# The shift of a softmax exponent: a row of the score matmul, or the bias column of the exponential

## The edit

The exponential gets the column `shift` as its bias, and the score matmuls read 48 rows instead of 49. The transfers of ones into the keys' rows 48 and 112 and of shifts into the queries' rows 48 and 112, the VectorE operation that spread the shift over 256 columns in bf16, and two semaphores are gone. The shift itself is now f32 and no longer rounded to bf16. ScalarE waits for it once, before its first key part.

```diff
-SHIFT_ROWS = [first + HEAD_ROWS for first in SIDES]
...
-        shift_bf = sb("shift_bf", [P, T], BF16)
...
-        side_rows, shift_row = (sem(n) for n in ("side_rows", "shift_row"))
...
-            for r in SHIFT_ROWS:
-                sp.dma_start(k_res[r:r + 1, :, :], ones_row[:, 0:SB, 0:NPAIR * T]).then_inc(side_rows, 16)
...
-            sp.wait_ge(shift_made, 1)
-            for r in SHIFT_ROWS:
-                sp.dma_start(q_st[r:r + 1, :, :].rearrange("r b (c t) -> r (b c) t", t=T),
-                             shift_bf[r:r + 1, :].unsqueeze(1).to_broadcast([1, QBUF * NPAIR, T]))\
-                  .then_inc(shift_row, 16)
...
             def shifts():
-                steps.done(dve.scalar_tensor_tensor(shift[:, :], flags[:, 0:1], -float(HD), flags[:, 1:2], ALU.mult,
-                                                    ALU.mult))
+                dve.scalar_tensor_tensor(shift[:, :], flags[:, 0:1], -float(HD), flags[:, 1:2], ALU.mult, ALU.mult)\
+                   .then_inc(shift_made, 1)
+                dve.wait_ge(shift_made, 1)
...
-                dve.tensor_scalar(shift_bf[:, :], zero[:, :].to_broadcast([P, T]), shift[:, :], None, ALU.add)\
-                   .then_inc(shift_made, 1)
+                steps.wait()
...
             guess_first(0)
+            act.wait_ge(shift_made, 1)
             act.wait_ge(scales_ready, 1)
...
                     act.activation(e_sb[:, i % EPAIRS, :].rearrange("p (a x) -> p a x", a=2),
-                                   sc[:, 2 * (i % 2):2 * (i % 2) + 2, :], ACT.Exp)\
+                                   sc[:, 2 * (i % 2):2 * (i % 2) + 2, :], ACT.Exp, bias=shift[:, :])\
                        .then_inc(exp_done, 1)
...
-                    if s == 0:
-                        pe.wait_ge(shift_row, 32)
-                        pe.wait_ge(side_rows, 32)
...
-                        rows_e = slice(first, first + HEAD_ROWS + 1)
+                        rows_e = slice(first, first + HEAD_ROWS)
```

More of the change, by code:

```diff
@@ L1829, in shifts @@
             def shifts():
-                steps.done(dve.scalar_tensor_tensor(shift[:, :], flags[:, 0:1], -float(HD), flags[:, 1:2], ALU.mult,
-                                                    ALU.mult))
+                dve.scalar_tensor_tensor(shift[:, :], flags[:, 0:1], -float(HD), flags[:, 1:2], ALU.mult, ALU.mult)\
+                   .then_inc(shift_made, 1)
+                dve.wait_ge(shift_made, 1)
                 dve.scalar_tensor_tensor(wk_col[:, :], col["lnc"], INV_SQRT_E, col["lnd"], ALU.mult, ALU.mult)\
                    .then_inc(scales_ready, 1)
-                steps.wait()
                 steps.done(dve.tensor_scalar(flags[:, 2:3], shift[:, :], -0.5 * SPREAD_MAX, None, ALU.is_lt))
```

## The computation

```python
def step(carry, i):
    qcur, prev, attn, cw, temp, done = carry
    qp = qcur @ lq_w.T + lq_b
    kp = k_full @ lk_w.T + lk_b
    vp = v_full @ lv_w.T + lv_b
    sq = _ln(qp, lnc_w)
    sk = _ln(kp, lnd_w)
    tscale = jnp.where(temp > 0, jax.lax.rsqrt(temp), jnp.float32(1.0))
    sq = sq * tscale
    scores = jnp.einsum('bhqd,bhkd->bhqk', sq, sk) * inv_sqrt_e
    ...
    probs = jax.nn.softmax(scores, axis=-1)
    out = jnp.einsum('bhqk,bhkd->bhqd', probs, vp)
    ...
    qcur_n = jnp.where(upd, qcur + iter_out, qcur)
```

## Where the time went without the edit

| What | Value |
|---|---|
| time, median of 3 runs | 195.41 us (195.0 to 197.08) |
| the profiled execution's own time | 198.09 us |
| span of its slowest core | 196.4 us |
| spans of its 8 cores | 187.3 to 196.4 us |
| TensorE busy | 168.5 us (86%) |
| ScalarE busy | 135.0 us (69%) |
| VectorE busy | 124.7 us (64%) |
| GpSimd busy | 59.7 us (30%) |

### One profiled run, no edit

One profiled execution on the slowest core, in us unless ns is written; L12 is line 12 of the kernel. 1 busy time (PEld: TensorE's weight loads), 2 busy tenths in 40 slices (PEclk: granted clock), 3 DMA queues, 4 the chain that ended last, 5 costly groups with the idle time before them and its releaser, 6 DMA issues.

```text
span 196.4 us, 4539 instructions; the slowest of 8 cores (187.3 to 196.4 us)
## 1 busy us (share of the span) xinstructions
PE 168.5 (86%) x1684; PEld 66.7 (34%) x1684; DVE 124.7 (64%) x421; ACT 135.0 (69%) x189; POOL 59.7 (30%) x98
## 2 busy tenths in 40 slices
PE   8919972689976799999999999999999999999810
PEld 8817422122222223333333324243333443233310
DVE  5765999983544538467578979665947543552550
ACT  2223341148878489999999878889897969998500
POOL 2700044603345434246416613252533120000000
PEclk9985995765899579999999999999999999999995
DMA  5875006963059866933662893233151504200000
GB/s 119 251 243 157 0 0 181 204 179 80 2 163 163 232 91 202 204 80 97 191 157 44 225 178 82 83 82 114 49 157 31 141 0 127 37 0 16 15 0 15
DMA packets 33687, 21.56 MB, mean 110 GB/s; under 512 B 2539, under 2 KB 33067, under 8 KB 33658
## 3 DMA queue, kind: packets, MB, share of 16 engines
q1 hardware_dynamic: 33226, 20.68, 42.2%
q10 hardware_dynamic: 432, 0.53, 1.2%
HBM read 12.39 MB, written 8.78 MB: 108 GB/s over the span
## 4 chain that ended last, share of the span: by engine, by line
PE 58%; DMA 13%; DVE 9%; issue 6%; ACT 4%; POOL 3%; SPq 3%; ACTq 0%; DVEq 0%; POOLq 0%
PE f_po L2345 26%; PE f_sc L2345 18%; PE f_px L2345 7%; DMA f_q_st<-f_q_scr 5%; DMA f_e_sb<-in_x 5%; PE f_px L2427 4%; ACT f_e_sb L2327 3%; DMA f_q_scr<-f_tp 3%; PE f_px L2384 3%; SPq L1689 1%; SPq L1705 1%; DVE f_q_rest L1980 1%; POOL f_tpk L2166 1%; DVE f_k_rest L1881 1%; DVE f_qk L1848 1%
## 5 line engine op out<-in xcount | busy, mean ns | idle before, releaser
L2327 ACT ACTIVATE f_e_sb<-f_sc 128x1024 f32<-128x1024 f32 x120 | 115.8, 1028 | 21.0 <-PE f_sc L2345 20.5
L2345 PE MATMUL f_sc<-f_q_st,f_k_res 49*128 49x256 bf16 x480 | 49.0, 285 | 6.5 <-DMA f_q_st<-f_q_scr 4.8
L2345 PE MATMUL f_po<-f_e_sb,f_v_low 128*32 128x256 f32 x480 | 39.5, 403 | 0.0
L2345 PE MATMUL f_po<-f_e_sb,f_v_res 128*16 128x256 f32 x480 | 38.8, 398 | 0.2 <-ACT f_e_sb L2327 0.2
L2345 PEld LDWEIGHTS f_sc<-f_q_st,f_k_res 49*128 49x128 bf16 x480 | 14.0, 95 | 52.5 <-ACT f_e_sb L2327 24.2
L1901 DVE COPY f_o_t<-f_po 128x256 f32<-128x256 f32 x30 | 12.7, 424 | 15.1 <-PE f_po L2345 14.4
L2158 POOL TENSOR_TENSOR f_q_n<-f_qk,f_yy 128x256 f32<-128x256 f32 x7 | 5.8, 825 | 39.7 <-DVE f_yy L1761 39.7
L2164 POOL TENSOR_TENSOR f_tp<-f_q_rest,f_zero 128x256 bf16<-128x256 f32 x15 | 9.6, 639 | 18.3 <-DVE f_q_rest L1980 18.3
L2345 PEld LDWEIGHTS f_po<-f_e_sb,f_v_low 128*32 128x32 f32 x480 | 9.7, 109 | 13.4 <-issue 12.8
L1911 DVE RECIPROCAL f_rden<-f_px 128x32 f32<-128x32 f32 x15 | 5.3, 356 | 12.6 <-PE f_px L2427 12.5
L2345 PEld LDWEIGHTS f_po<-f_e_sb,f_v_res 128*16 128x16 f32 x480 | 8.0, 95 | 13.9 <-issue 12.2
(11 more groups left out here) (160 smaller groups left out, 220.4 us busy)
## 6 DMA issues: line engine op xcount, KB each, us to landing
f_q_st<-f_q_scr SPq DMA_DIRECT2D x30, 192.0 KB, 3.7
f_q_scr<-f_tp SPq DMA_DIRECT2D x15, 192.0 KB, 2.0
f_k_res<-f_k_scr SPq DMA_DIRECT2D x14, 192.0 KB, 3.9
f_q_scr<-f_tp SPq DMA_DIRECT2D x15, 128.0 KB, 2.0
f_k_scr<-f_tpk SPq DMA_DIRECT2D x7, 192.0 KB, 2.1
f_q_scr<-f_tp SPq DMA_DIRECT2D x15, 64.0 KB, 3.1
f_e_sb<-in_x SPq DMA_DIRECT2D x2, 448.0 KB, 11.4
f_xt<-in_x_t SPq DMA_DIRECT2D x1, 896.0 KB, 14.6
```

Of the source, the lines that this page charges most:

```text
L2327: act.activation(e_sb[:, i % EPAIRS, :].rearrange("p (a x) -> p a x", a=2), sc[:, 2 * (i % 2):2 * (i % 2) + 2, :], ACT.Exp)\
L2345: return pe.matmul(out_, l, r, start=start, stop=stop)
```

## Measured

New time over old: 1.0212, so slower.

The changed kernel takes 200.33 us (median of 4 runs, 199.78 to 200.48); the kernel before, run beside it, takes 196.25 us (195.0 to 197.37). The ratio is 1.0212, with a 95% interval from 1.0119 to 1.0306: slower, by 4.1 us, of which the interval leaves 2.3 to 6.0 us.

What follows compares the result with a forecast made beforehand. Where the change acts, TensorE and ScalarE alternate, with ScalarE nearly full in some stretches; only its overflow reaches the end. +2.1 +1.5 -0.3 = +3.3 us gives 198.7 us, between 196.2 and 201.5 us.

Steps and rivals of the forecast that it cites:

- The price of a column: On ScalarE's exponentials: a column operand costs 86 to 91 ns whatever the function, 10.8 us over 120.
- The competing reading: On ScalarE: the 86 to 91 ns are latency hidden by overlapping exponentials; nothing added, 195.1 us; no separate chance given.
- The loss is only what does not fit: At the kernel's end: of ScalarE's added 10.8 us, only what exceeds its room in each stretch passes on.
- 2.1 us from the stretches: Three full ScalarE stretches: ten exponentials add 0.9 us to each, together 2.1 us too many.
- the three windows of 10 us: 80 to 90, 100 to 110 and 160 to 170 us: ScalarE would need 10.5, 10.8 and 10.8 us.
- The middle has room: Between full stretches: ScalarE doesn't set the pace throughout, as TensorE's other work fills much time; no separate size given.
- 1.5 us for neighbouring stretches and short bursts: Neighbours of the full stretches, bursts between TensorE's tasks, later key and query preparation: estimated +1.5 us, less room elsewhere.
- 0.3 us back from a shorter beginning: Before the first scores: four small transfers and a 348 ns VectorE operation gone, at most 0.3 us saved.
- 48 rows for 49 cost the same: TensorE's score matmuls: 48 instead of 49 rows stream the same 256 columns; nothing counted.

## Review

### Why the prediction was right

Forecast: 198.7 us, slower by 3.3 us; measured: 200.33 us, slower by 4.1 us. The main cause is the column operand of the exponential: it lengthens each of the 120 from 1028 to 1117 ns on ScalarE, and with nothing but a column of zeros added to the kernel before, it took 199.98 us against 195.79 (ratio 1.0205, like the change's 1.0212).

- **The price of a column, put at 86 to 91 ns from Ln with and without a bias column and from Copy with and without a scale column: right.** It is 89 ns in the length, and 93 ns in the spacing of exponentials that follow without a gap (0.904 to 0.997 us). The competing reading, that overlap hides it, fell with that. The Trainium skill ("ScalarE: Activation LUTs", section "What ACT_TABLE_LOAD costs") gives 186 ns + 0.833 ns for each element without a column and about 93 ns more for each column operand; an estimate from that for 1024 elements is 1039, 1132 and 1225 ns. The traces agree within 1.5%, with 1028, 1117 and, with a second column, 1212 ns.
- **The loss is only what does not fit; 2.1 us from the stretches in which ScalarE was busy 9.6 to 9.9 of 10 us: right.** On the mean of the cores the 32nd to the 53rd exponential rose from 22.75 to 24.08 us and the 99th to the 120th from 21.55 to 22.23 us, together 2.0 us. With the column on these 43 exponentials alone the same two rises appeared. That the totals agree so well is partly luck: the three windows of 10 us cover only part of these stretches, and the end, for which 0.8 us were put on the first 10 us, rose by 0.7 us in all of its 22, as TensorE's other work left ScalarE gaps again after 172 us.
- **The middle has room: right.** With the column on the 46 exponentials between them alone, their stretch rose by 0.2 of 55.3 us where an equal share of the loss for each exponential would have made 1.3 us. A step there kept its 8.97 us while ScalarE's waits in it shrank from 0.77 to 0.35 us.
- **1.5 us for neighbouring stretches and short bursts: near in size, which is luck.** It was an estimate without a sum and named its place only vaguely. The late stretches brought nothing beyond the 2.0 us. What is left lies before the 32nd exponential: with the column on the first 31 exponentials alone the time rose by 0.73% (0.23 to 1.24), 1.4 us; in the profiles the same stretch shows about 0.8 us, with much scatter.
- **0.3 us back from a shorter beginning: this step missed.** The changed kernel with the column taken out again had a ratio of 1.0053 (0.9978 to 1.0129) to the kernel before: no gain shows. The first exponential didn't start earlier either (38.9 against 38.2 us on the mean of the cores; 39.6 with the column taken out). Four transfers and a 348 ns VectorE operation went, but what the first scores wait for is the stacked queries, which on the slowest core landed at 39.5 us (issued at 33.4), against 39.2 us (issued at 34.0) before: the load began earlier and ended no earlier. The prediction had these queries landing 19 us after the shift rows were issued; it is 19 us after those rows had landed, and 23 us after their issue at 16.2 us, which changes nothing in the sum.
- **48 rows for 49 cost the same: right.** 285 ns for a score matmul and 95 ns for its weight load, in both.

By the profiles the end of the last exponential moved by 3.5 us on the mean of the cores, within the interval of 2.3 to 6.0 us: 0.7 us before the first exponential, 0.8 us from there to the 32nd, then 1.3, 0.0 and 0.7 us, and 0.1 us for the length of the last. The first two, 1.5 us together, lie where the cores of one execution scatter by more than that. How much of them is the column, how much the changed beginning and how much chance stays open, and so does the rest up to the medians' 4.1 us.

### What to carry to other kernels

- An operand is work of the engine that reads it. Before a constant moves from a matmul's row, which cost nothing here, into the column operand of an engine's most frequent instruction, multiply: 120 x 89 ns = 10.7 us of ScalarE.
- Then ask stage by stage what fits. Of those 10.7 us about 3 to 4 reached the end: about half of what fell where ScalarE was busy nearly all the time (2.0 of 43 x 0.089 = 3.8 us), next to nothing where it waited 0.8 us in each step. The share over the whole span (69%) told nothing of this.
- What the constant costs can be read from pairs of one engine's instructions in the trace that differ in the operand, before anything is built.

### What the runs showed that was not expected

The cores of one execution differ by more than the change is worth, and the difference arises before the 32nd exponential. In the changed kernel the cores view has, with span and mean granted TensorE clock:

```profile
core 4: 198.7 us, clock 0.916
...
core 7: 191.1 us, clock 0.968
```

The windows of core 4 and then of core 7 (length; busy us of PE, PEld, DVE, ACT and POOL; clock; DMA share; GB/s) show where:

```profile
40.00:60.00 20.00, 17.64 (x154) 5.48 (x152) 9.26 (x24) 15.75 (x21) 6.92 (x10) 0.77 0.43 106
60.00:80.00 20.00, 17.91 (x192) 5.66 (x186) 11.53 (x40) 17.09 (x22) 9.48 (x14) 0.83 0.81 175
80.00:100.00 20.00, 18.89 (x233) 6.34 (x233) 11.75 (x40) 19.94 (x25) 7.62 (x11) 1.00 0.59 144
```

```profile
40.00:60.00 20.00, 15.86 (x192) 5.15 (x192) 10.85 (x33) 18.92 (x27) 8.79 (x12) 1.00 0.66 151
60.00:80.00 20.00, 18.13 (x222) 6.25 (x222) 12.64 (x42) 19.03 (x25) 9.73 (x14) 1.00 0.78 160
80.00:100.00 20.00, 18.51 (x234) 6.12 (x230) 13.75 (x46) 19.94 (x26) 8.41 (x13) 1.00 0.46 120
```

From 40 to 80 us core 4 was granted 0.77 and 0.83 of full speed where core 7 had all of it (0.77 is a mean over time of the levels 1.2 and 2.4 GHz). It starts its 32nd exponential at 84.4 us, core 7 at 76.6 us; the last ones end at 187.0 and 179.3 us. Of the 7.8 us at the 32nd, 3.1 us are there at the first exponential already (40.2 against 37.1 us), and 7.7 us are left at the last: from the 32nd on all cores keep the same pace. The lower clock goes with the later start; no run here changed the clock alone, so that it is the cause is not shown. The time of the slowest core mixes what the code costs with what befell that core in the first 80 us, and it was the later stages, read on all cores, that could tell some tenths of a microsecond apart.
